# Self attention scores of four lanes at once, and units ordered by halves of heads

## What was changed

Units of the second tile are numbered with the half of a lane's heads outermost: units 4 to 7 are the first halves of lanes 0 to 3, units 8 to 11 the second halves. The score products of units 0 to 3 are one group over four lanes, those of units 4 to 7 as well, and the latter stand between the turns of units 2 and 3. Units 8 and 9, and 10 and 11, are still scored in pairs.

```diff
--- before.py
+++ after.py
@@ -623,8 +623,7 @@
         norm1 = Norm("norm1", [banks[2][:, t * P:(t + 1) * P] for t in range(NT)])
         norm2 = Norm("norm2", [banks[5][:, 0:P], banks[0][:, 0:P]])
         norm3 = Norm("norm3", [banks[5][:, 0:P], banks[4][:, 0:P]])
-        self_att = SelfAttention("self", [(0, lane, 0) for lane in range(HL)] + [(1, 2 * pair + lane, part) for pair in range(2) for part in range(2)
-                                                                                  for lane in range(2)],
+        self_att = SelfAttention("self", [(0, lane, 0) for lane in range(HL)] + [(1, lane, part) for part in range(2) for lane in range(HL)],
                                  [0, 1, 2, 3] * 3, [4, 7] * 6, "DDDD" + "ADADADAA", [5, 0], [5, 0])
         cross = CrossAttention("cross", [(t, 2 * pair + lane, part) for t in range(NT) for pair in range(2) for part in range(2) for lane in range(2)],
                                [0, 5, 1, 4] * 4, [6, 7] * 8, "AD" * 8, [3, 3], [2, 2])
@@ -1033,9 +1032,8 @@
                 warm_up(pe, 2, banks[0])
                 project()
                 pe.wait_ge(cast, 1)
-                self_att.pe_scores(pe, (0, 1))
                 await_(pe, self_att.qz_ready, 1)
-                self_att.pe_scores(pe, (2, 3))
+                self_att.pe_scores(pe, (0, 1, 2, 3))
                 values()
                 mean_products()
                 warm_up(pe, 10, banks[4])
@@ -1043,10 +1041,9 @@
                 extras()
                 await_(pe, ctx_kan.basis, 0)
                 self_att.pe_turn(pe, 1)
-                self_att.pe_scores(pe, (4, 5))
                 self_att.pe_turn(pe, 2)
+                self_att.pe_scores(pe, (4, 5, 6, 7))
                 self_att.pe_turn(pe, 3)
-                self_att.pe_scores(pe, (6, 7))
                 pe.wait_ge(extra_out, 1)
                 self_att.pe_values(pe, 0, 0)
                 self_att.pe_values(pe, 0, 1)
```

## The program it belongs to

```python
def _L0_attn_ref(x, qk_w, qk_b, v_w, cproj_w, resid_gain, skip_gain, centre_gain):
    ...
    scores = jnp.einsum('bhqd,bhkd->bhqk', q, k) / jnp.sqrt(jnp.float32(hd))
    causal = jnp.tril(jnp.ones((s, s), dtype=bool))
    neg = jnp.finfo(scores.dtype).min
    scores = jnp.where(causal, scores, neg)
    attn = jax.nn.softmax(scores, axis=-1)
    ...
    new_attn = resid_gain * attn + skip_gain * eye[None, None] - centre_gain * uniform[None, None]
    out = jnp.einsum('bhqk,bhkd->bhqd', new_attn, v)
    out = out.transpose(0, 2, 1, 3).reshape(b, s, d)
    out = out @ cproj_w
    return out

    x = x + _L0_attn_ref(_layernorm(x, axis=-1), ...)
    x = x + _L0_xattn_ref(_layernorm(x, axis=-1), ctx_1024, ctx_1024, mask_SxS2_ff0, ...)
    x = x + _L0_ffn_ref(_layernorm(x, axis=-1), ...)
```

## The kernel as it stood

| | |
|---|---|
| time, median of 3 runs | 111.22 us (111.13 to 111.35) |
| the profiled execution's own time | 111.13 us |
| its span (slowest core) | 109.3 us |
| TensorE busy | 98.6 us (90%) |
| VectorE busy | 75.3 us (69%) |
| ScalarE busy | 70.0 us (64%) |
| GpSimd busy | 43.4 us (40%) |
| self attention's score products (L432) | 6.8 us in 64 records |
| self attention's row maxima (L442) | 7.7 us, 684 ns each |
| exponentials in 9.5 to 33 us (L335) | 11.1 us, 450 ns each |

### Profiler output for the unedited kernel

The page is one execution under the profiler, slowest core; times in us unless marked ns, Lnnn a source line. Parts: engine busy times, 40 slices in busy tenths (PEclk is TensorE's granted clock), DMA queues, the critical chain, the costliest instruction groups (busy, mean ns, idle before and its releaser), DMA issues.

```text
span 109.3 us, 2534 instructions; the slowest of 8 cores (108.5 to 109.3 us)
## 1 busy us (share of the span) xinstructions
PE 98.6 (90%) x883; PEld 75.7 (69%) x883; DVE 75.3 (69%) x255; ACT 70.0 (64%) x181; POOL 43.4 (40%) x61
## 2 busy tenths in 40 slices
PE   5999999999999698999779997989999797996891
PEld 2336757778788598999679975758678554763590
DVE  0915889865864279996774265897888497898731
ACT  5016999395868899849701137797698998991210
POOL 7150969999999999997000000000000000000000
PEclk9999999999999999999999999999999999999999
DMA  3899999999950000000000000000000000000001
GB/s 76 157 239 309 319 337 303 335 332 316 345 217 7 0 6 0 0 0 0 6 0 0 0 0 0 0 6 0 3 6 0 3 0 0 6 0 0 0 0 48
DMA packets 3180, 9.23 MB, mean 84 GB/s; under 512 B 352, under 2 KB 1632, under 8 KB 3168
## 3 DMA queue, kind: packets, MB, share of 16 engines
q1 hardware_dynamic: 3168, 9.08, 26.9%
HBM read 8.94 MB, written 0.13 MB: 83 GB/s over the span
## 4 chain that ended last, share of the span: by engine, by line
PE 65%; ACT 19%; DVE 10%; issue 3%; ACTq 0%; DVEq 0%
PE bank L346 10%; PE bank L968 8%; PE bank L973 8%; PE bank L183 8%; PE bank L464 7%; PE bank L432 6%; PE bank L375 4%; ACT ctx_kan_u L511 4%; PE bank L1017 3%; ACT ctx_kan_u L517 3%; ACT exps L335 2%; ACT probs L356 2%; PE bank L387 2%; PE bank L422 1%; ACT bank L529 1%
## 5 line engine op out<-in xcount | busy, mean ns | idle before, releaser
L749 POOL TENSOR_TENSOR spl<-spl,scaler 128x384 f32<-128x384 f32 x24 | 23.5, 1009 | 3.5 <-DMA spl<-in_spline 3.5
L346 PE MATMUL bank<-consts,exps 128*128 128x128 f32 x112 | 16.3, 278 | 1.1 <-ACT exps L335 0.8
L335 ACT ACTIVATE exps<-bank,cross_row_max 128x256 f32<-128x256 f32 x32 | 13.4, 482 | 5.1 <-DVE cross_row_max L475 5.0
L346 PEld LDWEIGHTS bank<-consts,exps 128*128 128x128 f32 x112 | 12.4, 141 | 4.6 <-ACT exps L335 3.2
L475 DVE CUSTOM_DVE_ANT_0 bank<-bank,mask_q 128x256 f32<-128x256 f32 x32 | 12.6, 455 | 3.1 <-PE bank L464 3.1
L360 DVE COPY probs<-bank 128x512 f32<-128x512 f32 x15 | 10.3, 689 | 5.8 <-PE bank L346 4.9
L335 ACT ACTIVATE exps<-bank,self_row_max 128x128 f32<-128x128 f32 (+1 forms) x32 | 11.1, 450 | 1.9 <-DVE self_row_max L442 1.9
L183 PE MATMUL bank<-idle_in 128*128 128x512 bf16 x26 | 9.0, 511 | 1.2 <-DVE idle_in L1172 1.2
L356 ACT ACTIVATE probs<-bank 128x512 f32<-128x512 f32 x13 | 7.8, 599 | 2.7 <-PE bank L346 2.6
L968 PE MATMUL bank<-x_kan_planes,spl 128*128 128x128 f32 x64 | 8.0, 278 | 1.4 <-DVE x_kan_planes L561 1.4
L464 PE MATMUL bank<-cross_k,cross_qz 32*128 32x256 f32 x64 | 9.1, 400 | 0.0
(11 more groups left out here) (137 smaller groups left out, 193.6 us busy)
## 6 DMA issues: line engine op xcount, KB each, us to landing
spl<-in_spline SPq DMA_DIRECT2D x6, 768.0 KB, 13.1
out_w<-in_out_w SPq DMA_DIRECT2D x1, 640.0 KB, 21.3
scaler<-in_scaler SPq DMA_DIRECT2D x3, 192.0 KB, 7.7
base<-in_base SPq DMA_DIRECT2D x1, 576.0 KB, 15.6
rope_c<-in_rope SPq DMA_DIRECT2D x1, 576.0 KB, 19.7
ffn_i<-in_ffn SPq DMA_DIRECT2D x1, 576.0 KB, 21.4
uniform<-in_uniform SPq DMA_DIRECT2D x1, 256.0 KB, 8.0
mask_q<-in_mask_q SPq DMA_DIRECT2D x1, 256.0 KB, 19.8
```

What stands on the lines that cost most here:

```text
L335: last = nc.scalar.activation(exps[u % len(exps)][:, g * w:(g + 1) * w], bank[:, g * w:(g + 1) * w], ACT.Exp, bias=self.row_max[t][:, h:h ...
L346: last = nc.tensor.transpose(banks[self.turn_bank[u]][:, b * P:(b + 1) * P], exps[u % len(exps)][:, b * P:(b + 1) * P], ident)
L749: nc.gpsimd.tensor_tensor(dst, kan_w(r, c), scaler[:, r], ALU.mult).then_inc(done, 1)
```

## On the chip

Slower: a run takes 0.85% more time than it did.

The changed kernel takes 111.98 us (median of 6 runs, 111.89 to 112.81) against 111.14 us for the kernel before (median of 6 runs on the same chips, 110.97 to 111.35). The ratio is 1.0085, with a 95% interval of 1.0064 to 1.0107: it is slower.

What follows compares the result with a forecast made beforehand. TensorE sets the pace, with ScalarE's exponentials a second full chain from 9.9 to 19.2 us. Most of the 0.7 us lead is given back, leaving 0.1 to 0.5 us gained: 110.95 us, between 110.4 and 111.6.

Steps and rivals of the forecast that it cites:

- Four lanes score in the time of two: Score products on TensorE: four lanes together take about 1.1 us instead of twice 1.06.
- The first group gains little: First tile's scores: waiting for both query copies until 10.30, masks and products end near 12.3 instead of 12.6; exponentials unmoved.
- TensorE comes to unit 9's turn (its four transposes) 0.7 us ahead: Second tile: row maxima start only 0.1 us earlier, yet TensorE reaches unit 5's and unit 9's turns about 0.7 ahead.
- Lane 1's value products would wait for the copy of unit 9: Second tile: lane 1's values need unit 9 instead of 7, so await VectorE's copy; most of the 0.7 is given back.
- That copy would end near 31.2 us instead of 31.93: VectorE's copy of unit 9, before from 31.24 to 31.93, ends near 31.2; lane 1's values (0.5) and turn 10 follow.
- A split block of value products costs nothing: Second tile's value products: no cost of splitting was stated; lane 1's values were counted at 0.5 us.
- The slower way out: Unit 9's copy stays at 31.9, pushing lane 1's values, turns 10 and 11 back 0.5 us: 111.7 us; slower by over 0.2%: 0.23.
- Behind ScalarE's last copy nothing is given back: After ScalarE's last copy (33.25 before), coming 0.1 to 0.5 us earlier, nothing is added or removed; that is the end gain.

## Looking back

### Why the prediction missed

The main cause of the measured outcome: the new order of the units puts VectorE's copy of unit 9 on TensorE's path. With the new order alone, all scores still in pairs, the kernel took 112.14 us, 1.0100 times the kernel before; TensorE stood 0.77 us before lane 1's value products until that copy had ended, and ScalarE's first step for the context's second tile came 0.97 us later, counted from its eviction of the keys. With the complete change, groups of four included, it comes 1.06 us later and the time is 1.0085 times that of before. So the two groups bring back nothing that shows.

- **Four lanes score in the time of two: right.** The second tile's group of four took 1.08 us for 16 records, a pair 1.06 us for 8. The Trainium skill, in "TensorEngine Tiling (Array Packing)", section Theoretical Speedup, gives up to 4x for a dimension of at most 32; from two lanes to four this trace shows very nearly the doubling that follows from it.
- **The first group gains little: right, and less than forecast.** Its scores were to end near 12.3 us instead of 12.6. They ended at 12.54 instead of 12.57: TensorE stood 1.25 us for the queries with all four masks still to do.
- **TensorE comes to unit 9's turn (its four transposes) 0.7 us ahead: wrong, and the step on which the gain hung.** It came 0.09 us late, counted from the eviction of the keys. I let the second tile's row maxima begin 0.1 us sooner than before; they began at 20.65 instead of 20.35 us. The forecast's own time for the end of the group, 20.4 us, left no room for maxima before 20.35. A pair before handed over its two units while VectorE was still busy, so VectorE took them up without waiting. The group of four needs the bank of unit 3, which ScalarE empties at 19.2 us, and it finishes all its units together near 20.6 us, so ScalarE's next exponentials begin 0.3 us later (21.37 instead of 21.07), not sooner. TensorE, rid of a microsecond of work in each group, stands 0.74 us for exponentials in three waits, where it had none in this stretch before. With the first tile's scores back in pairs the maximum still began at 20.64, though VectorE stood idle 0.57 us before it, so the first group's late maxima do not set it. The first group alone, in the old order, gave a time 1.0006 times that before. The Trainium skill, in "TensorEngine Tiling (Array Packing)", section PSUM Bottleneck, warns that tiling speeds up TensorE and not the emptying of its banks. The trace agrees: the row maxima, which read the banks, took 1.29 us for two units and 1.28 before, and four exponentials took 1.57 us in both kernels.
- **Lane 1's value products would wait for the copy of unit 9: right in kind.** This was named, as what gives back most of a gain.
- **That copy would end near 31.2 us instead of 31.93: wrong.** It ran from 31.36 to 32.05. The forecast moved it forward with the turn ahead of it. But the turn came no sooner, and the copy was not held by the turn: on VectorE it begins 0.9 us after the residual sum ahead of it, in both kernels, and 0.51 us after the turn has ended. With the copy put ahead of the residual sum it began 0.04 us after the turn had ended, TensorE stood 0.30 us instead of 0.77, and the time was 1.0051 times that of before. So the pause, harmless before, was 0.47 of the 0.77 us that TensorE stood.
- **A split block of value products costs nothing: an unspoken assumption, wrong by 0.2 us.** The two blocks take 1.99 us from the start of the first to the turn behind the second (30.78 to 32.77), of which 0.77 is idle: 1.22 us of work where the single block took 1.02. This is also why moving lane 1's value products back by one turn and one plane of the context's products, which removes the wait entirely, got back only half of the time: 1.0041 times that of before. There the cut itself cost 0.27 us.
- **The slower way out was named with 111.7 us**: the copy keeps its place and everything behind lane 1's products moves back by 0.5 us. This is the way that came about, with 0.97 us in place of 0.5. The copy's end at 31.93 and 0.5 us of products already make 32.43 for a turn that before began at 31.68, so 0.75; the rest is 0.14 us from the copy's end to the products' start and 0.07 because half a block takes 0.57 us. The path was foreseen and mis-sized, and held for the less likely one.
- **Behind ScalarE's last copy nothing is given back: right.** Idle times of TensorE further on are the same in the two traces, and the delay reaches the end: 1.06 us at ScalarE's step, about 1.05 us at the end of the span (both counted from the eviction of the keys), 0.84 us between the medians of the times.

### What to carry to other kernels

Before the order of units is changed, list for each consumer the last producer it now needs, on which engine that one runs and when it ended before; a producer that ended beside its consumer, harmlessly, is a wait once the consumer needs it: up to the producer's end, and here 0.14 us more. Twice the parallel work on one engine is worth something only if the engine ahead frees its buffers sooner and the engine behind takes the results sooner; a group that ends all at once can hand over its first result later than a pair does (here by 0.3 us). Where work in column strips is cut in two, count the cut: here 0.20 us with only a wait between the halves, 0.27 us with other work between them.

### What the runs showed of the hardware

- A border between products in four column strips and full-width ones costs time each way. From their start to the start of the next work, blocks of 8, 24 and 32 records took 0.36, 0.80 and 1.02 us in the kernel before, and 16 records 0.57 us with lane 1's products moved back: by estimate from these four, 0.14 us for a block and 0.0275 us for each record. A plane of four records took 0.45 us before full-width work and 0.54 us before the strips; a turn behind the strips took 0.66 us, behind a plane 0.60. The Trainium skill, in "TensorEngine Tiling (Array Packing)", section Key Properties, states that changing the tiling mode drains TensorE; the trace agrees that the border costs time, 0.09 us ahead of the strips and 0.06 us behind them beside the block's own 0.14, but no run shows that a drain is what takes it.
- VectorE pauses 0.9 us between the residual sum of the first tile and the copy behind it, on all eight cores and in every kernel with that order (0.89 to 0.92), although the turn that the copy needs had ended 0.5 us before the copy began in the changed kernel. With the two swapped VectorE's only idle time there, 0.63 us, was ended by the turn, and the residual sum was followed by the next instruction after 0.03 us. The second tile's residual sum, with other work behind it, shows no pause either (43.00 to 43.28, the next at 43.31 in the changed kernel). So the sum alone does not bring the pause; the pair in this order, or the place between the two instructions, still can. On four of the eight cores of the changed kernel no packet of an instruction queue moved between 29.0 and 31.4 us, and the pause was there all the same. What it is stays open; only the swap was tried.
